# Last attention: output products as float32r triples, and the router's norm applied on ScalarE

### What does this kernel compute?

```python
# seventh block: 2 x 512 queries, 16 heads of 128, latents of 64 (keys) and 96 (queries)
kv_c = kv @ W_kvc;  q_c = q @ W_dq
q_nope = (q_c @ W_uq).reshape(b, lq, H, HD).transpose(0, 2, 1, 3)
q_rope = _rope((q_c @ W_qr).reshape(b, lq, H, R).transpose(0, 2, 1, 3), lq)
k_nope = (kv_c @ W_uk).reshape(b, lk, H, HD);  v = (kv_c @ W_uv).reshape(b, lk, H, HD)
k_rope = _rope(kv_c @ W_kr, lk)
scores = (einsum(q_nope, k_nope) + einsum(q_rope, k_rope)) * scale
attn = softmax(where(good, scores, -1e30))
out = einsum('bhqk,bkhd->bqhd', attn, v).reshape(b, lq, H * HD)
x = x + out @ W_o
# eighth block
h = _layernorm(x);  router_logits = h @ gate_w
weights, selected = top_k(router_logits, 8);  weights = softmax(weights)
x = x + sum over the 8 experts of weight * down(silu(gate(h)) * up(h))
```

### What does the change do?

Three things change. `tensor_y` takes the attended latents and `Bw` as high and low parts and multiplies them with `mm3`; ScalarE's copies of both now write the high parts, and VectorE gains a subtraction for each low part (`vector_join` four times ahead of the loop, `op6l` once a step). ScalarE's two copies of a half step stand ahead of its exponentials, and VectorE's reciprocal stands behind its query and mask work. For the router's first three groups, VectorE computes only the shift and ScalarE applies the norm to the rows.

```diff
@@ -237,7 +237,6 @@
     m.qch, m.QSh, m.qcl, m.QSl = [a(n, [96, 1024], F32R) for n in ("qch", "QS6h", "qcl", "QS6l")]
     m.op6h, m.op6l = [[a(f"op6{n}{i}", [P, 256], F32R) for i in range(2)] for n in "hl"]
     assert a.at <= third
-    m.Bw = Room(nc, fourth)("Bw", [P, 8, 256])
     a = Room(nc, fourth)
     m.Bwh, m.Bwl = [a("Bw" + n, [P, 8, 256], F32R) for n in "hl"]
     a = Room(nc, fifth)
@@ -247,7 +246,6 @@
     m.p6n = [a(f"p6n{i}", [P, 4, 128]) for i in range(5)]
     m.mn6n, m.su6n, m.ri6n = [[a(f"{n}6n{i}", [P, 4]) for i in range(5)] for n in ("mn", "su", "ri")]
     m.pt6n = [a(f"pt6n{i}", [P, 2, 256]) for i in range(3)]
-    m.op6 = [a(f"op6{i}", [P, 256]) for i in range(2)]
     a = Room(nc, fifth)
     m.qf = [a(f"qf{i}", [P, 256]) for i in range(2)]
     m.qs = [a(f"qs{i}", [P, 256]) for i in range(2)]
@@ -2328,8 +2326,8 @@
     norm, prev = m.next_norm, m.xfinal
     m.norm = norm
     qrh, qrl = m.qrh, m.qrl
-    ab, abh, abl, bo, m.joined = [sig(n, c) for n, c in (
-        ("qkv", 2), ("qkv_hi", 4), ("qkv_lo", 4), ("qkv", 4), ("qkv_hi", 4))]
+    ab, abh, abl, bo, boh, m.joined = [sig(n, c) for n, c in (
+        ("qkv", 2), ("qkv_hi", 4), ("qkv_lo", 4), ("qkv", 4), ("qkv_hi", 4), ("qkv_lo", 4))]
     qc, qch, qcl = sig("latents", 2), sig("latents_hi", 2), sig("latents_lo", 2)
     m.qcl_done, m.abl_done, m.qrl_done = qcl, abl, qrl
     by2h, by2l = [a[:].rearrange("p (a b) m -> p a b m", b=2) for a in (m.QWh, m.QWl)]
@@ -2384,8 +2382,7 @@
 
     def scalar_join(q):
         A.wait_ge(*bo.at(q + 1))
-        A.copy(m.Bw[:, 2 * q:2 * q + 2, :], B[join_bank(q)][:].rearrange("p (m n) -> p m n", m=2)).then_inc(
-            m.joined.sem, 1)
+        A.copy(m.Bwh[:, 2 * q:2 * q + 2, :], B[join_bank(q)][:].rearrange("p (m n) -> p m n", m=2)).then_inc(boh.sem, 1)
 
     def scalar_compress(n):
         A.wait_ge(*qc.at(n + 1))
@@ -2407,6 +2404,12 @@
         m.first_query["scalar"]()
         scalar_compress(1)
 
+    def vector_join(q):
+        p = slice(2 * q, 2 * q + 2)
+        V.wait_ge(*boh.at(q + 1))
+        V.tensor_tensor(m.Bwl[:, p, :], B[join_bank(q)][:].rearrange("p (m n) -> p m n", m=2),
+                        m.Bwh[:, p, :].bitcast(F32), ALU.subtract).then_inc(m.joined.sem, 1)
+
     def vector_compress(n):
         w = slice(n * 512, n * 512 + 512)
         V.wait_ge(*qch.at(n + 1))
@@ -2428,6 +2431,8 @@
         norm.vector_low(2)
         norm.vector_low(3)
         m.first_query["vector"]()
+        for q in range(4):
+            vector_join(q)
         vector_compress(1)
 
     def gpsimd_rope_low():
@@ -2589,10 +2594,11 @@
     sc, mn, ri, tr, pt, pn = [sig(n, c) for n, c in (
         ("scores", 32), ("masked", 64), ("recip", 32), ("probs_T", 32), ("probs_T_sbuf", 32), ("probs_p", OWN))]
     ex, pnv = sig("exps", 64), sig("places", 32 - OWN)
-    pv, oh, y = [sig(n, 32) for n in ("heads", "heads_hi", "heads_out")]
-    m.heads_read = oh.at(32)
+    pv, oh, ol, y = [sig(n, 32) for n in ("heads", "heads_hi", "heads_lo", "heads_out")]
+    m.heads_read = ol.at(32)
     m.queries_done, m.y_done = qlat.at(32), y.at(32)
     m.scatter_steps = 4
+    shift = sig("row_shift", 3)
 
     def routing(k):
 
@@ -2658,7 +2664,7 @@
         if k == 0:
             T.wait_ge(*m.rows_done.at(1))
         else:
-            T.wait_ge(*oh.at(k))
+            T.wait_ge(*ol.at(k))
         for s in range(2):
             i = T.matmul(B[6][64 * s:64 * s + 64, 0:256], m.KC[:, k // 8, :], m.pt6n[k % 3][:, s, :], start=True,
                          stop=True, tile_position=(0, 64 * s))
@@ -2666,12 +2672,13 @@
 
     def tensor_y(k):
         g, p = divmod(k, 8)
-        T.wait_ge(*oh.at(k + 1))
+        T.wait_ge(*ol.at(k + 1))
         if p == 0 and g:
             T.wait_ge(*x.at(2 * g))
         for h in range(2):
-            i = T.matmul(B[7][:, h * 256:h * 256 + 256], m.op6[k % 2][:, h * 128:h * 128 + 128], m.Bw[:, p, :],
-                         start=(p == 0 and h == 0), stop=(p == 7 and h == 1), skip_group_check=True)
+            c = slice(h * 128, h * 128 + 128)
+            i = mm3(T, B[7][:, h * 256:h * 256 + 256], m.op6h[k % 2][:, c], m.op6l[k % 2][:, c], m.Bwh[:, p, :],
+                    m.Bwl[:, p, :], p == 0 and h == 0, p == 7 and h == 1, skip_group_check=True)
         i.then_inc(y.sem, 1)
 
     def tensor():
@@ -2712,7 +2719,7 @@
 
     def scalar():
         for k in range(74):
-            if 3 <= k < 67:
+            if 64 <= k < 67:
                 scalar_exp((k - 3) // 2, (k - 3) % 2)
             if 0 < k < 64 and k % 2 == 0:
                 scalar_query(k // 2)
@@ -2723,9 +2730,16 @@
             if 9 <= k < 73 and k % 2:
                 q = (k - 9) // 2
                 A.wait_ge(*pv.at(q + 1))
-                A.copy(m.op6[q % 2][:], B[6][:, 0:256]).then_inc(oh.sem, 1)
+                A.copy(m.op6h[q % 2][:], B[6][:, 0:256]).then_inc(oh.sem, 1)
+            if 3 <= k < 64:
+                scalar_exp((k - 3) // 2, (k - 3) % 2)
             if k >= 26:
                 g, ago = routing(k)
+                if ago == 4:
+                    A.wait_ge(*shift.at(g + 1))
+                    for t in (2 * g, 2 * g + 1):
+                        A.activation(m.row7[:, t, 0:D], m.X[:, t, :], ACT.Identity, scale=m.rs[:, t:t + 1],
+                                     bias=m.sh[:, t:t + 1]).then_inc(r.norm.hn.sem, 1)
                 if ago == 6:
                     r.scalar_turned(g, bank)
                 if ago == 9:
@@ -2762,6 +2776,15 @@
             if k == 3:
                 m.vector_window()
                 V.wait_ge(*m.window.at(1))
+            if k >= 10 and k % 2 == 0:
+                q = (k - 10) // 2
+                V.wait_ge(*oh.at(q + 1))
+                V.tensor_tensor(m.op6l[q % 2][:], B[6][:, 0:256], m.op6h[q % 2][:].bitcast(F32),
+                                ALU.subtract).then_inc(ol.sem, 1)
+            if 0 < k < 64 and k % 2 == 0:
+                vector_query(k // 2)
+            if 3 <= k < 67 and k % 2:
+                vector_masked((k - 3) // 2)
             if 5 <= k < 69 and k % 2:
                 q = (k - 5) // 2
                 V.wait_ge(*ex.at(2 * q + 2))
@@ -2771,16 +2794,15 @@
                     p = m.p6n[q % 5]
                     V.tensor_tensor(p[:], p[:], m.ri6n[q % 5][:].unsqueeze(2).to_broadcast([P, 4, NEAR]),
                                     ALU.mult).then_inc(pnv.sem, 1)
-            if 0 < k < 64 and k % 2 == 0:
-                vector_query(k // 2)
-            if 3 <= k < 67 and k % 2:
-                vector_masked((k - 3) // 2)
             if k >= 26:
                 g, ago = routing(k)
                 if ago == 1:
                     r.vector_stats(g, done)
                 if ago == 3:
-                    r.norm.vector_apply(g)
+                    p = slice(2 * g, 2 * g + 2)
+                    V.wait_ge(*r.norm.rstd.at(g + 1))
+                    V.scalar_tensor_tensor(m.sh[:, p], m.mv[:, p, 0], -1.0, m.rs[:, p], ALU.mult,
+                                           ALU.mult).then_inc(shift.sem, 1)
                 if ago == 8:
                     r.vector_mask(g, bank)
                 if ago == 10:
```

### What does the profiler show before the change?

One profiled execution on the slowest core, in us unless ns is written; L12 is line 12 of the kernel. 1 busy time (PEld: TensorE's weight loads), 2 busy tenths in 40 slices (PEclk: granted clock), 3 DMA queues, 4 the chain that ended last, 5 costly groups with the idle time before them and its releaser, 6 DMA issues.

```text
span 655.4 us, 14121 instructions
## 1 busy us (share of the span) xinstructions
PE 603.3 (92%) x4932; PEld 503.5 (77%) x4936; DVE 504.9 (77%) x1498; ACT 425.8 (65%) x1150; POOL 363.7 (55%) x524
## 2 busy tenths in 40 slices
PE   3998989998899978999999999999879999999987
PEld 2986877776579954467888887877669999999964
DVE  6495389999965777967556878876988999999576
ACT  3635568948945349867776665655336999999720
POOL 6615857985610032843453487877751667777730
PEclk9999998999989999999999999999899999999989
DMA  8999222300020023007900021154545999998295
GB/s 312 342 278 284 116 54 71 130 1 2 1 51 1 2 74 168 1 2 252 346 3 1 13 80 56 72 196 140 169 155 204 304 317 317 317 323 288 93 371 223
DMA packets 47699, 100.49 MB, mean 153 GB/s; under 512 B 7390, under 2 KB 27951, under 8 KB 46246
## 3 DMA queue, kind: packets, MB, share of 16 engines
q1 hardware_dynamic: 40374, 82.33, 37.7%
q0 software_dynamic: 7248, 17.18, 7.1%
HBM read 60.04 MB, written 43.12 MB: 157 GB/s over the span
## 4 chain that ended last, share of the span: by engine, by line
PE 55%; DVE 22%; POOL 10%; ACT 7%; issue 4%; DMA 1%; DVEq 0%; POOLq 0%; ACTq 0%
PE bank L351 11%; PE bank L353 11%; PE bank L352 11%; PE bank L2645 3%; PE bank L3680 3%; PE bank L2673 3%; DVE st L384 2%; POOL hl L1240 2%; PE bank L2663 2%; ACT p6n L2709 2%; DVE HN L404 2%; PE bank L3763 1%; PE bank L2653 1%; DVE pt L1453 1%; DVE sc6n L2754 1%
## 5 line engine op out<-in xcount | busy, mean ns | idle before, releaser
L3919 POOL DMA_INDIRECT rows_out<-ye,di x87 | 91.6, 1053 | 45.7 <-issue 22.4
L3330 POOL DMA_INDIRECT slots_in<-row,si x64 | 67.5, 1054 | 22.7 <-issue 15.8
L2709 ACT ACTIVATE p6n<-sc6n,mn6n 128x128 f32<-128x128 f32 x128 | 50.3, 395 | 39.8 <-DVE mn6n L2754 39.8
L2812 POOL TENSOR_SCALAR p6n<-p6n,ri6n 128x128 f32<-128x128 f32 x120 | 44.3, 387 | 47.3 <-DVE ri6n L2768 47.0
L351 PE MATMUL bank<-x7h,w7h 128*96 128x192 f32 x232 | 62.9, 271 | 0.0
L353 PE MATMUL bank<-x7h,w7l 128*96 128x192 f32 x232 | 58.7, 253 | 0.0
L352 PE MATMUL bank<-x7l,w7h 128*96 128x192 f32 x232 | 58.4, 252 | 0.0
L351 PE MATMUL bank<-w7h,h7h 96*128 96x256 f32 x164 | 48.8, 297 | 8.4 <-DVE X L3469 5.4
L398 POOL TENSOR_TENSOR rs<-ve,neghalf 128x2 f32<-128x2 f32 x32 | 23.4, 731 | 59.1 <-DVE ve L392 58.8
L3153 DVE TENSOR_TENSOR w7l<-w7f,w7h 128x640 fp32r<-128x640 f32 x60 | 49.5, 826 | 3.3 <-ACT w7h L3148 2.0
L3148 ACT CAST w7h<-w7f 128x640 fp32r<-128x640 f32 x64 | 47.3, 742 | 0.0
(11 more groups left out here) (477 smaller groups left out, 2183.0 us busy)
## 6 DMA issues: line engine op xcount, KB each, us to landing
w7f<-in_w SPq DMA_DIRECT2D x64, 320.0 KB, 4.6
xe<-slots_in SPq DMA_DIRECT2D x29, 432.0 KB, 5.8
slots_in<-zt SPq DMA_DIRECT2D x7, 1728.0 KB, 19.0
rows_out<-zt SPq DMA_DIRECT2D x8, 1024.0 KB, 10.9
rw<-rows_out SPq DMA_DIRECT2D x3, 2048.0 KB, 12.7
w0raw<-in_w SPq DMA_DIRECT2D x3, 768.0 KB
wo<-in_w_o SPq DMA_DIRECT2D x1, 2048.0 KB
raw<-in_w SPq DMA_DIRECT2D x2, 704.0 KB, 9.5
```

What stands on the lines that cost most here:

```text
L2709: a = A.activation(m.p6n[q % 5][:, i, :], m.sc6n[q % 3][:, i, :], ACT.Exp, bias=m.mn6n[q % 5][:, i:i + 1], scale=-1.0, accum_out=m.su6n[q ...
L2812: a = G.tensor_scalar(p, p, m.ri6n[q % 5][:, i:i + 1], 1.0, ALU.mult, ALU.mult)
L3330: G.indirect_dma_start(out=m.buf_in, out_offset=bass.IndirectOffsetOnAxis(ap=m.si7[:, t, j:j + 1], axis=0), in_=m.row7[:, t, :], in_offset ...
L3919: G.indirect_dma_start(out=m.buf_out, out_offset=bass.IndirectOffsetOnAxis(ap=m.di7[:, q:q + 1], axis=0), in_=m.ye7[q % NY][:], in_offset= ...
```

### What were the times without the change?

| quantity | value |
|---|---|
| time, median of 3 (lowest to highest) | 660.23 us (658.08 to 660.46) |
| the profiled execution's own time | 658.17 us |
| its span in the profile | 655.4 us |
| mean granted clock of TensorE, share of full | 0.987 |
| TensorE matmul busy | 603.3 us (92%) |
| VectorE busy | 504.9 us (77%) |
| ScalarE busy | 425.8 us (65%) |
| GpSimd busy | 363.7 us (55%) |
| output product, its share of the chain that ended last | 3% |

### What was predicted before the run?

TensorE bounds undisturbed steps, VectorE the router's bursts, GpSimd next: gains of 4.6, some 3 to 4 and 0.5 us, minus 1.7 at the start and about 1.5 in bursts, net 5 to 5.5; 655.0 us, range 650.5 to 660.5.

### Faster or slower?

About level: a run takes 0.45% more time than it did.

The changed kernel took 662.06 us (median of 15; 660.01 to 665.21) where the kernel before took 659.55 us (657.27 to 660.94) in the same comparison: ratio 1.0045, 95% interval 1.0029 to 1.0062. A ratio here is worked out from all runs of a comparison and is not the quotient of the two medians, which would be 1.0038. The forecast was 655.0 us; the kernel became slower, by about 3 us.

A forecast was written before the change was run, and what follows sets the result against it.

The forecast's parts named there:

- the later reciprocal eats slack: Router cycles from the first scatter on: a cycle shrinks by only some 2.5 us, and the later reciprocal eats slack; unpriced.
- return only part: Router bursts: norm rows moved to ScalarE give back only part of VectorE's added subtraction time, 13 us in all.
- The gain on TensorE: Last attention's output product: 1.06 us becomes about 0.71, 0.35 us less a step, 11 us over 32 steps if TensorE paced everywhere.
- 1.5 us for all the bursts together: Router bursts, where VectorE is the chain: its added subtraction lengthens steps, costing about 1.5 us of the gain.
- the forecast's first steps: Last attention, 13 steps ahead of the scatters: a gain of 4.6 us.
- its late start: Before the first score: VectorE's four splits, 0.69 us each, delay the start by about 1.7 of 2.8 us.
- forecast 3 to 4: Two router cycles bounded by GpSimd and VectorE: a gain of some 3 to 4 us.
- forecast 0.5 faster: Last steps of the last attention: a gain of 0.5 us.
- The forecast's rival: VectorE's extra 13 us lengthens each router burst by 2 us, starves GpSimd of reciprocals; 662 us; chance of slower 0.08.

### Why was the prediction wrong?

**The main cause of the slowdown.** The change puts ScalarE's application of the norm behind two exponentials in ScalarE's queue, on a path that the new order of work has just made critical. TensorE then stands still ahead of the router's transposes, 2.4 us in the trace, and what follows the transposes comes later too. Two runs show it. With those rows moved ahead of the exponentials and nothing else changed, the kernel took 658.27 us, ratio 0.9980 to before, where the change as made has 1.0045; the time from rstd to the transposes fell from 3.37, 3.30 and 3.28 us to 2.78, 2.11 and 2.16 us, and the loop ended 3.5 us earlier (158.42 against 161.92 us after the rstd ahead of it). Over the same stretch of work (156 us, from 298 us on, and from 296.7 us with the rows moved) the listed waits of TensorE fell from 8.7 to 5.4 us: the 2.4 us for the rows are gone, those for the router's mask fell from 1.4 to 0.5 and those for the low parts of the attended latents from 1.9 to 1.4, and 0.6 us for GpSimd's normalisation came in. With the norm back on VectorE and all else as changed it took 658.69 us, ratio 0.9997. The Trainium skill, in "PSUM — Partial Sum Buffer", section "Engine vs sequencer instructions", calls the queues of ScalarE, VectorE and GpSimd strict FIFO. By that rule a ready instruction waits behind one that isn't, and the trace agrees: the shift was ready at 388.76 us, the rows started at 390.01.

**Neither half of it costs alone.** With the output products as float32r triples (six passes for the two products of a step), all four combinations of the other two parts were run; these are the ratios to the kernel before:

| | norm on VectorE | norm on ScalarE |
|---|---|---|
| old order | 1.0024 | 1.0028 |
| new order | 0.9997 | 1.0045 |

In the old order the norm's move costs 0.04%, less than the runs can tell from nothing, in the new order 0.48%, about 3 us. The same move with plain products and the old order gave 0.9994: there the transposes came 4 to 5 us after rstd anyway. With plain products, the new order and the norm on ScalarE it was 1.0019, but the fourth combination with plain products wasn't run, so what makes that 0.19% stays open.

The order's share is, by the traces, the reciprocal: it now follows VectorE's mask, GpSimd's normalisation waits for it, and the rstd stands behind that normalisation. These lines lead to the first group's rstd, before and then in the changed kernel (start us, us, engine, line, operation):

```profile
345.22 0.17 DVE L392 TENSOR_SCALAR ve<-mv 128x2 f32<-128x2 f32 x1
345.30 0.17 DVE L2768 RECIPROCAL ri6n<-su6n 128x4 f32<-128x4 f32 x1
345.57 1.42 POOL L2812 TENSOR_SCALAR p6n<-p6n,ri6n 128x128 f32<-128x128 f32 x4 [2.59 <-DVE ri6n L2768]
346.95 0.72 POOL L398 TENSOR_TENSOR rs<-ve,neghalf 128x2 f32<-128x2 f32 x1
```

```profile
347.53 0.17 DVE L390 TENSOR_SCALAR ve<-mv 128x2 f32<-128x2 f32 x1
...
348.45 0.18 DVE L2791 RECIPROCAL ri6n<-su6n 128x4 f32<-128x4 f32 x1
348.73 1.58 POOL L2834 TENSOR_SCALAR p6n<-p6n,ri6n 128x128 f32<-128x128 f32 x4 [2.59 <-DVE ri6n L2791]
350.27 0.71 POOL L396 TENSOR_TENSOR rs<-ve,neghalf 128x2 f32<-128x2 f32 x1
```

From the variance (`ve`) to rstd it is 1.73 us before and 2.74 us now, and so it is, within 0.01 us, in every kernel with the old and with the new order. The first rstd comes 58.6 us after the one ahead of the loop in all four kernels with the new order, in all four with the old one 57.1 to 57.2. No run moved the reciprocal alone. The forecast had "the later reciprocal eats slack" as a remark without a price, and did not follow it to the rstd.

**The step that failed first: the norm's rows were booked as relief.** The forecast said that the rows which go to ScalarE "return only part" of VectorE's new work, so a gain. It priced an instruction by the engine it leaves and did not ask where in the other engine's queue it lands and who waits for it. On VectorE the move saved 0.73 - 0.16 = 0.57 us a group (two rows against one shift), but from rstd to the transposes it cost 0.6 to 1.1 us a group (3.37, 3.30 and 3.28 us against 2.78, 2.18 and 2.19 with the norm back on VectorE), on the path that sets the end.

**The gain on TensorE was sized at twice its value.** This is the second step that failed. The forecast took 1.06 us for the plain product from the chain of waits and 6 x 0.12 = 0.71 us for the new one. But the 1.06 holds the start of a first pass, which the six passes also have: in the chain of waits theirs are 0.31 us for the first and 0.12 for each of five more, 0.91 us. Measured start to start, from the product's first pass to the second pass of the query behind it, it is 0.93 us (318.03 to 318.96) against 1.09 before (395.50 to 396.59). The step went from 4.25 to 4.08 us, 0.17 less instead of 0.35; over 32 steps the ceiling was 5.4 us, not 11. The Trainium skill's page "FP8 and Floating Point Precision", section "TensorE Precision Notes", gives true float32 four passes; with the 0.12 us of a float32r pass an estimate is 8 passes against 6, 0.24 us less, nearer to the 0.17 measured than the forecast was. The trace shows two records for each plain product, so it can't show four passes.

**VectorE's subtraction does lengthen the router's bursts, and was not the cause.** The timeline of VectorE in such a burst, first of the kernel before, then of the changed one:

```profile
370.85 0.42 DVE L2742 TENSOR_TENSOR qs<-bank,sint 128x256 f32<-128x256 f32 x1
...
375.46 0.42 DVE L2742 TENSOR_TENSOR qs<-bank,sint 128x256 f32<-128x256 f32 x1
```

```profile
372.88 0.42 DVE L2782 TENSOR_TENSOR op6l<-bank,op6h 128x256 fp32r<-128x256 f32 x1
373.22 0.42 DVE L2756 TENSOR_TENSOR qs<-bank,sint 128x256 f32<-128x256 f32 x1
...
377.82 0.42 DVE L2782 TENSOR_TENSOR op6l<-bank,op6h 128x256 fp32r<-128x256 f32 x1
```

VectorE works without a gap in both, so a step of the burst grew from 4.61 to 4.94 us by the subtraction's 0.33, over three steps about 1 us a group; the forecast had 1.5 us for all the bursts together. With the products plain again and all else as changed, the step was 4.61 us once more (366.95 to 371.56). The longer burst takes back much of what TensorE gains in a cycle (8 x 0.17 = 1.4 us). As the cause of the slowdown it falls, since the kernel with the norm back on VectorE has more VectorE work and lost nothing.

**Where the rest of the forecast's gain went.** The kernel with the rows moved ahead of the exponentials (658.27 us, ratio 0.9980) is the change without its main fault, and it gained 0.2% where 5 us, 0.8%, were forecast. Its trace against the one before, in three stretches: up to the first group's transposes it was 0.8 us faster (61.38 against 62.18 us after the rstd ahead of the loop; the forecast's first steps less its late start gave 4.6 - 1.7 = 2.9). Over the next two cycles it was 1.0 us faster (72.66 against 73.63; forecast 3 to 4, less 1.5 for the bursts). From the third to the fourth group's transposes it was 1.2 us slower (24.38 against 23.18; forecast 0.5 faster). This last stretch is longer in every kernel with the new order: 24.1 us with plain products where the old order has 23.1 and 23.2, and 24.4 to 24.5 us with triples where the old order has 23.6. So the new order itself costs 0.7 to 1.0 us there, which the forecast didn't have; which of its two parts does it, no run shows.

**The float32r product needed its order.** With the product as the only change the kernel took 660.78 us, ratio 1.0024: TensorE waited 4.9 us (before: 1.7) for ScalarE's copy of the transposed probabilities, which stands behind exponentials. With the new order on top, that wait is gone and the ratio is 0.9997. The forecast saw no such link.

**The start** was delayed less than the forecast's 1.7 us: the first output product came 22.24 us after the rstd ahead of the loop (313.93 - 291.69) against 21.41 (311.23 - 289.82), 0.83 us. **The forecast's rival** had the time right, 662 us, by luck: it made VectorE's extra 13 us the cause, with 2 us more in each burst, where a burst grew by about 1 us and the kernel with still more VectorE work lost nothing. That GpSimd gets its reciprocals late is so, but the cause is their new place in VectorE's queue, and it cost 3 us only together with the norm's move.

### What carries over to other kernels?

Before an instruction moves to another engine, look up what stands ahead of it in that engine's queue, what those instructions wait for, and how much later than its input the consumer came before: here the transposes came 4 to 5 us after rstd where the path over ScalarE needs 3.3 us, which made the move free, and a reordering elsewhere used up that slack. When a change has several parts, each that frees or delays something should be followed to the one shared path (here rstd, shift, rows, transposes), since here two parts, neither of which costs anything without the other beside the new product, cost about 3 us together. And take the gain of a cheaper product from the distance between its neighbours, start to start with the same fill on both sides, not from its own entry in the chain.

### What did the runs show of the hardware?

Float32r passes of 256 columns left 0.12 us apart, with 0.22 us between the first and the second of a product, and the two plain float32 products that six of them replace were only 0.17 us a step slower. ScalarE's application of the norm to a tile of 128 x 256 took 0.59 us, and a pair of them 1.07 to 1.10 us, against 0.73 us for the pair on VectorE in the kernel before. The path is longer by more than the difference of these, since ScalarE also needs a shift computed first: in the second group it took 2.05 us from the start of rstd to the end of the rows with the rows moved ahead of the exponentials (386.00 to 388.05), and 1.49 us with the norm on VectorE (385.46 to 386.95).
